# The residual sum of the out projection moved from VectorE to TensorE and ScalarE, one scan per unit in the last sequence, and a shifted schedule, in a fused Mamba and mixture-of-experts kernel

### What does this kernel compute?

```python
def _mamba_block(x, ...):
    xn = layernorm(x) * ln_g + ln_b
    u, z = split(xn @ W_in)
    u2 = silu(causal_conv(u, conv_w) + conv_b)
    x_dbl = u2 @ W_xp                     # dt_lo, Bm, Cm
    dt = softplus(dt_lo @ W_dt + b_dt)
    A = -exp(A_log)
    def step(h, inp):                     # lax.scan over the 512 tokens, h is (channels, 16 states)
        dt_t, B_t, C_t, u_t = inp
        dA = exp(dt_t[..., None] * A)
        h = dA * h + (dt_t * u_t)[..., None] * B_t[:, None, :]
        return (h, einsum('ben,bn->be', h, C_t))
    y = (ys + u2 * D_param) * silu(z)
    return x + res_scale * (y @ W_out)

x = x + _mamba_block(_layernorm(x))
x = x + _ffn(_layernorm(x))   # (silu(x@sw1+sb1)*(x@sw3+sb3)) @ sw2 + sb2, plus two of eight
                              # gelu experts per token chosen by its index, averaged
```

### Which lines change?

1. Out projection: a product of the identity by `xin` opens the PSUM group of `wo`, so the bank holds the residual sum; `w_out` is scaled by `res_scale` once beforehand. The sum on VectorE (`wo` in its tables) is gone: `ln2` takes its statistics from the PSUM bank, and ScalarE copies the bank to `x1`. The last job's `xn2` reads the bank too.
2. The sum, transposition and store of sequence 0's second stage (`fo0` to `fo2`, `fo`, `bt`, `store`) move from units 31 to 38 to units 39 to 42.
3. In sequence 3 the first token of each half has decay zero, by `dt` set to 1e32 there; `dt_at` keeps the true value, and the state carried over is multiplied by its decay in `h_end` and added into the first column of the drive on GpSimd. So one scan instruction takes a unit's 1,024 columns where its two decay rows are neighbours (13 of 16 units). ScalarE's copies of zeros into the decays are gone.
4. `hot` products: twelve go at unit 14, eight come at unit 57, and five and four in the closing list. The sums of units 61 and 62 into `yacc` change places in order.

```diff
 EARLY = {
-           10: [("hot", 8)], 11: [("hot", 8)], 12: [("bias", 0)], 13: [("z0", 1), ("z1", 1)], 14: [("hot", 12)]},
-    "DVE": {0: [("tr1", 1)]},
+           10: [("hot", 8)], 11: [("hot", 8)], 12: [("bias", 0)], 13: [("z0", 1), ("z1", 1)],
+           39: [("fo0", 0), ("fo1", 0), ("fo2", 0)], 41: [("bt", 0)]},
+    "DVE": {0: [("tr1", 1)], 42: [("bt", 0)]},
...
 FFN = {
-    "PE": {4: ["wo"], 8: ["tr2"], 10: ["s0", "s1"], 11: ["g0", "g1"], 13: ["eu0", "eu1"], 15: ["fo0"],
-           16: ["fo1", "fo2"], 21: ["bt"]},
-    "ACT": {7: ["xn2"], 8: ["tr2"], 10: ["s"], 12: ["g"], 14: ["eu"], 17: ["fo"]},
-    "DVE": {-8: ["y0"], 0: ["y1"], 5: ["wo", "ln2"], 22: ["bt"]},
+    "PE": {4: ["wo"], 8: ["tr2"], 10: ["s0", "s1"], 11: ["g0", "g1"], 13: ["eu0", "eu1"], 16: ["fo0", "fo1", "fo2"], 21: ["bt"]},
+    "ACT": {5: ["wo"], 7: ["xn2"], 8: ["tr2"], 10: ["s"], 12: ["g"], 14: ["eu"], 17: ["fo"]},
+    "DVE": {-8: ["y0"], 0: ["y1"], 5: ["ln2"], 22: ["bt"]},
...
 TAIL = {
-           8: [("eu0", 2), ("eu1", 2)], 9: [("wo", 3)], 10: [("fo0", 2)], 11: [("fo1", 2), ("fo2", 2)], 12: [("tr2", 3)],
+           8: [("eu0", 2), ("eu1", 2)], 9: [("hot", 8), ("wo", 3)], 10: [("fo0", 2)], 11: [("fo1", 2), ("fo2", 2)], 12: [("tr2", 3)],
...
 LAST = {
-    "PE": [("acc", 3), ("wo", 4), ("fo0", 3), ("fo1", 3), ("fo2", 3), ("tr2", 4), ("sh", 4), ("gh", 4), ("eh", 4), ("bt", 3),
+    "PE": [("acc", 3), ("wo", 4), ("fo0", 3), ("fo1", 3), ("fo2", 3), ("hot", 5), ("tr2", 4), ("hot", 4), ("sh", 4), ("gh", 4), ("eh", 4), ("bt", 3),
            ("fo0", 4), ("fo1", 4), ("fo2", 4), ("bt", 4)],
-    "ACT": [("fo", 3), ("tr2", 4), ("sh", 4), ("gelu", 4), ("eh", 4), ("fo", 4), ("store", 4)],
-    "DVE": [("y3", 3), ("wo", 4), ("ln2", 4), ("xn2", 4), ("gh", 4), ("bt", 3), ("bt", 4)],
+    "ACT": [("wo", 4), ("fo", 3), ("tr2", 4), ("sh", 4), ("gelu", 4), ("eh", 4), ("fo", 4), ("store", 4)],
+    "DVE": [("y3", 3), ("ln2", 4), ("xn2", 4), ("gh", 4), ("bt", 3), ("bt", 4)],
...
         def weigh(eng, on, b, hf):
...
+            out, in0, in1, cuts = wdt[:, b % 2, hf], dt[:, b % 2, hf], u2[:, b % 2, hf], stretches(b)
+            if cuts:
+                out, in0, in1 = (v.rearrange("p (s t) -> p s t", s=cuts) for v in (out, in0, in1))
+                on.tensor_tensor(out=out[:, :, 0], in0=dt_at[:, hf, 0:cuts], in1=in1[:, :, 0], op=ALU.mult)
+                out, in0, in1 = out[:, :, 1:], in0[:, :, 1:], in1[:, :, 1:]
...
+                if t0:
+                    link(ins)
+                    firsts = range(N * LATE, N * LATE + length(LATE) * (hf + 1))
+                    pool.wait_ge(end_ok, sum(not on_pool(i) for i in firsts))
+                    pool.wait_ge(end_pool_ok, sum(on_pool(i) for i in firsts))
+                    at = by_state(drive[:, g % DRIVES], states)[:, :, 0]
+                    ins = tt(out=at, in0=at, in1=h_end[:, hf, n0:n0 + states], op=ALU.add)
+                ins.then_inc(drive_ok, 1)
...
+                elif s == "wo":
+                    m, k = full(s, b)
+                    cs = slice(chunks(b).start, chunks(b).stop)
+                    act.wait_ge(stat2_ok, chunks_to(b))
+                    if 1 <= b <= LATE:
+                        act.wait_ge(x1b_ok, b)
+                        act.wait_ge(xn2_ok, chunks_to(b - 1))
+                    fn(x1[:, cs, :].rearrange("p c d -> p (c d)"), m[:, tokens_of(b)], ACT.Identity).then_inc(x1_ok, 1)
...
                 elif s == "wo":
...
+                    mm(m[:, tokens_of(b)], ident[:, :], xin[:, seq, cs].rearrange("p c d -> p (c d)"), start=True, stop=False)
+                    for hf in range(HALF):
+                        pe.wait_ge(yg_ok, 2 * (b + 1) if b < JOBS - 1 else 2 * b + hf + 1)
                         for c in chunks(b):
-                            for hf in range(HALF):
-                                ins = mm(m[:, c * D:(c + 1) * D], yg[:, hf, c * 128:(c + 1) * 128], w_out[:, hf, :],
-                                         start=(hf == 0), stop=(hf == 1))
+                            ins = mm(m[:, c * D:(c + 1) * D], yg[:, hf, c * 128:(c + 1) * 128], w_out[:, hf, :],
+                                     start=False, stop=(hf == 1 and c == chunks(b).stop - 1))
                     ins.then_inc(filled, 1)
...
+                    if merged(g) and together:
+                        dve.wait_ge(decay_ok, 2 * g + 2)
+                        src = decay[:, at:at + 2].rearrange("p k t -> p (k t)")
+                        v.tensor_tensor_scan(h_sb[:, :, :].rearrange("p k t -> p (k t)") if on_pool(g) else src, src,
+                                             drive[:, g % DRIVES].rearrange("p k t -> p (k t)"), 0.0,
+                                             ALU.mult, ALU.add).then_inc(scan_ok, 2)
...
-                        for i in range(2):
-                            n, at = n0 + 2 * k + i, slice(T // 2 * i, T // 2 * i + T // 2)
-                            ins = v.tensor_tensor_scan(hs_row[k][:, at], kept(r)[:, at], drive[:, g % DRIVES, k, at],
-                                                       h_end[:, hf, n:n + 1], ALU.mult, ALU.add)
-                        ins.then_inc(scan_ok, 1)
...
-                elif s == "wo":
...
-                    v.scalar_tensor_tensor(out=x1[:, cs, :].rearrange("p c d -> p (c d)"), in0=m[:, at], scalar=rs_col[:, :],
-                                           in1=xin[:, b, cs].rearrange("p c d -> p (c d)"),
-                                           op0=ALU.mult, op1=ALU.add).then_inc(x1_ok, 1)
-                    dve.wait_ge(x1_ok, j + 1)
-                    dve.sem_inc(freed[k], 1)
                 elif s == "ln2":
-                    stats(x1, stat2, mv2, stat2_ok, mv2_ok, seq_of(b), chunks(b), chunks_to(b - 1))
+                    stats(full("wo", b)[0][:, :].rearrange("p (c d) -> p c d", c=CH), stat2, mv2, stat2_ok, mv2_ok, seq_of(b), chunks(b), chunks_to(b - 1))
```

More of the change, by code:

```diff
@@ L36 @@
 LEAD = 2
+MERGED = N * LATE
+FLOOR, RESET = 1e-28, 1e32
 ON_POOL, LATE_POOL = (1, 5, 10, 13), (1, 5, 9, 13)
@@ L56 @@
     "PE": {0: [("dt1", 0)], 4: [("cols2", 0)], 5: [("tr1", 2)], 9: [("tr1", 3)],
-           10: [("hot", 8)], 11: [("hot", 8)], 12: [("bias", 0)], 13: [("z0", 1), ("z1", 1)], 14: [("hot", 12)]},
-    "DVE": {0: [("tr1", 1)]},
+           10: [("hot", 8)], 11: [("hot", 8)], 12: [("bias", 0)], 13: [("z0", 1), ("z1", 1)],
+           39: [("fo0", 0), ("fo1", 0), ("fo2", 0)], 41: [("bt", 0)]},
+    "DVE": {0: [("tr1", 1)], 42: [("bt", 0)]},
     "ACT": {1: [("sp1", 0)], 3: [("u", 1)], 4: [("cols2", 0)], 5: [("tr1", 2), ("diag", 0)], 9: [("tr1", 3)], 11: [("xres", 0)],
-            12: [("bias", 0)], 13: [("e2h", 0)], 14: [("z", 1)], 16: [("xres", 1)], 33: [("xres", 2)], 48: [("xres", 3)]},
-    "POOL": {2: [("wdt1", 0)]}, "SP": {},
+            12: [("bias", 0)], 13: [("e2h", 0)], 14: [("z", 1)], 16: [("xres", 1)], 33: [("xres", 2)], 40: [("fo", 0)], 48: [("xres", 3)]},
+    "POOL": {2: [("wdt1", 0)], 43: [("x1b", 1)]}, "SP": {42: [("store", 0)]},
 }
+MOVED = [(s, 0) for s in ("fo0", "fo1", "fo2", "bt", "fo", "store")] + [("x1b", 1), ("y0", 0)]
 PROJ = {
@@ L156, in early_half, with merged, stretches @@
     return slice(at, at + T // 2)
+def merged(g):
+    return g >= MERGED
+def stretches(b):
+    return 0 if not merged(N * b) else 2 if b == LATE else 1
 def tokens_of(j):
@@ L166, in added_after @@
         return []
+    if g == UNITS - 2:
+        return [g - 1, g]
     return [g, g - 1] if g % length(g // N) and on_pool(g - 1) else [g]
@@ L186, in order @@
                 behind += [(s, c) for s in FFN[engine].get(u - N * (c + 1), [])
-                           if (c < LATE - 2 or s not in ("bt", "store")) and (s, c) != ("y0", 0)]
+                           if (c < LATE - 2 or s not in ("bt", "store")) and (s, c) not in MOVED]
         yield from behind + ahead if engine in ("PE", "ACT") else ahead + behind
@@ L267, in build @@
         drive = sb("drive", [128, DRIVES, 2, T])
-        h_end = sb("h_end", [128, HALF, N])
+        h_end, decay_at = sb("h_end", [128, HALF, N]), sb("decay_at", [128, HALF, N])
+        dt_at, reset = sb("dt_at", [128, HALF, 2]), sb("reset", [128, 2])
         hc = sb("hc", [128, HCS, 2, T])
@@ L332, in weigh @@
                 eng.wait_ge(scan_ok, 2 * (N * (b - 2) + PAIRS * (hf + 1)))
[L333 removed]
+            out, in0, in1, cuts = wdt[:, b % 2, hf], dt[:, b % 2, hf], u2[:, b % 2, hf], stretches(b)
[3 more added lines that the diff above has]
+                out, in0, in1 = out[:, :, 1:], in0[:, :, 1:], in1[:, :, 1:]
+            on.tensor_tensor(out=out, in0=in0, in1=in1, op=ALU.mult).then_inc(wdt_ok, 1)
         def store(eng, j, jj):
@@ L443, in _ @@
             nc.gpsimd.memset(zeros[:, :], 0.0)
+            nc.gpsimd.memset(reset[:, :], RESET)
             link(nc.gpsimd.memset(ident[:, :], 0.0))
@@ L458, in unit @@
                 size = 2 * T // states
-                nc.gpsimd.tensor_tensor(out=by_state(drive[:, g % DRIVES], states),
```

(87 more changed lines are left out.)

14 lines of the change are left out of this document (2 added, 12 removed), and 4 rows, old and new, of the table TAIL.

### What does the profiler show before the change?

The page is one execution under the profiler, slowest core; times in us unless marked ns, Lnnn a source line. Parts: engine busy times, 40 slices in busy tenths (PEclk is TensorE's granted clock), DMA queues, the critical chain, the costliest instruction groups (busy, mean ns, idle before and its releaser), DMA issues.

```text
span 278.5 us, 3236 instructions
## 1 busy us (share of the span) xinstructions
PE 249.3 (90%) x914; PEld 147.6 (53%) x914; DVE 243.0 (87%) x348; ACT 203.6 (73%) x358; POOL 222.4 (80%) x138
## 2 busy tenths in 40 slices
PE   6896998999999995999999978799986895998984
PEld 5772443456644532435544533255874493777873
DVE  4879999999989899999899699999899998979511
ACT  2457778997885839998888179999948989577042
POOL 5373999999979899899999867999799999842110
PEclk9999999999999999799999999999999898899978
DMA  6748994268890000968910014788601000001001
GB/s 149 172 119 264 374 386 184 68 242 254 303 344 8 0 9 15 272 226 308 313 75 2 0 47 150 219 319 270 251 0 38 0 4 1 0 0 38 0 4 38
DMA packets 25376, 38.06 MB, mean 137 GB/s; under 512 B 1727, under 2 KB 8692, under 8 KB 25358
## 3 DMA queue, kind: packets, MB, share of 16 engines
q1 hardware_dynamic: 25104, 37.72, 41.6%
q0 software_dynamic: 96, 0.07, 0.2%
q10 hardware_dynamic: 158, 0.07, 0.1%
HBM read 36.54 MB, written 1.31 MB: 136 GB/s over the span
## 4 chain that ended last, share of the span: by engine, by line
PE 56%; DVE 16%; ACT 14%; issue 7%; POOL 5%; DMA 1%; SPq 0%; DVEq 0%; ACTq 0%
PE yacc L818 26%; PE bank L871 7%; DVE decay L1068 5%; ACT decay L572 3%; ACT decay L564 3%; POOL drive L459 2%; PE yacc L834 2%; DVE h_sb L1068 2%; PE bank L898 2%; PE bank L984 2%; DVE h_sb L1073 2%; PE bank L925 2%; PE bank L878 2%; PE yacc L812 2%; ACT he L769 2%
## 5 line engine op out<-in xcount | busy, mean ns | idle before, releaser
L459 POOL TENSOR_TENSOR drive<-wdt,bcbc 128x1024 f32<-128x1024 f32 x63 | 147.6, 2371 | 12.5 <-DVE decay L1068 5.9
L1068 DVE TENSOR_TENSOR_SCAN decay<-decay,drive 128x512 f32<-128x512 f32 x82 | 95.9, 1213 | 1.4 <-ACT decay L564 1.1
L818 PE MATMUL yacc<-hc,ident 128*128 128x512 f32 (+1 forms) x240 | 92.8, 518 | 3.9 <-DVE hc L1107 1.8
L564 ACT ACTIVATE decay<-dt,a_neg 128x512 f32<-128x512 f32 x96 | 61.9, 680 | 16.9 <-DVE hc L1102 8.4
L818 PEld LDWEIGHTS yacc<-hc,ident 128*128 128x128 f32 x240 | 45.3, 195 | 40.7 <-issue 31.5
L1102 DVE TENSOR_TENSOR hc<-decay,bcbc 128x1024 f32<-128x1024 f32 x37 | 45.3, 1224 | 1.1
L472 POOL TENSOR_TENSOR hcp<-h_sb,bcbc 128x1024 f32<-128x1024 f32 x16 | 37.9, 2368 | 8.3 <-DVE h_sb L1068 4.0
L1068 DVE TENSOR_TENSOR_SCAN h_sb<-decay,drive 128x512 f32<-128x512 f32 x28 | 32.6, 1206 | 0.0
L572 ACT ACTIVATE decay<-dt,a_neg 128x255 f32<-128x255 f32 (+1 forms) x64 | 27.0, 460 | 6.0 <-DVE hc L1102 4.2
L818 PE MATMUL yacc<-hcp,ident 128*128 128x512 f32 (+1 forms) x80 | 30.1, 507 | 0.0
L549 ACT ACT_TABLE_LOAD x18 | 23.1, 1283 | 1.5
(11 more groups left out here) (154 smaller groups left out, 334.5 us busy)
## 6 DMA issues: line engine op xcount, KB each, us to landing
bcbc<-bc_scratch SPq DMA_DIRECT2D x64, 512.0 KB, 6.9
xin<-in_L_attn_x_dram SPq DMA_DIRECT2D x8, 128.0 KB, 3.6
w_e<-in_L_ffn_w_dram SPq DMA_DIRECT2D x2, 512.0 KB
out_dram<-res SPq DMA_DIRECT2D x6, 128.0 KB, 2.4
w_s<-in_L_ffn_sw_dram SPq DMA_DIRECT2D x3, 128.0 KB
w_in<-in_L_attn_W_in_dram SPq DMA_DIRECT2D x1, 256.0 KB, 3.9
bc_scratch<-small SPq DMA_DIRECT2D x4, 64.0 KB, 1.6
out_dram<-res SPq DMA_DIRECT2D x3, 64.0 KB, 2.1
```

The lines of the kernel that those rows point to most:

```text
L459: nc.gpsimd.tensor_tensor(out=by_state(drive[:, g % DRIVES], states), in0=wdt[:, b % 2, hf, t0:t0 + size].unsqueeze(1).broadcast_to([128, ...
L564: fn(kept(r), dt[:, b % 2, hf, :], ACT.Exp, scale=a_neg[:, hf, n:n + 1]).then_inc(decay_ok, 1)
L818: ins = mm(y, ident[:, :], by_state(product(g), states)[:, i], start=(first and i == 0), stop=(last and i == states - 1))
L1068: v.tensor_tensor_scan(hs_row[k], kept(r), drive[:, g % DRIVES, k], 0.0, ALU.mult, ALU.add).then_inc(scan_ok, 1)
```

### How long did it take before?

| what | value |
|---|---|
| median of three runs | 280.46 us (277.98 to 280.85) |
| profiled execution's own time | 280.34 us |
| span of the profiled execution | 278.5 us |
| granted TensorE clock, mean | 0.971 |
| PE (TensorE matmul) busy | 249.3 us, 90% |
| DVE (VectorE) busy | 243.0 us, 87% |
| POOL (GpSimd) busy | 222.4 us, 80% |
| ACT (ScalarE) busy | 203.6 us, 73% |

### Faster or slower?

Change in run time: -3.0%.

| | before | changed kernel |
|---|---|---|
| median | 280.36 us (277.98 to 280.85, 4 runs) | 271.08 us (270.70 to 272.89, 4 runs) |
| span of the profiled execution | 278.5 us | 268.9 us |
| granted TensorE clock, mean of that execution | 0.971 | 0.986 |

The ratio is 0.970, 95% interval 0.963 to 0.977. On another chip the changed kernel took 272.01 us beside 282.11, ratio 0.968 (0.960 to 0.975).

What follows compares the result with a forecast made beforehand. The prediction took VectorE to bound most of the last sequence. It summed 3 us (scans), 1 (residual sum), 0.6 (closing chain) and 0.4 (moved FFN sum) to 5 us gained, so 275.4 us, range 271.5 to 279.2.

Steps and rivals of the forecast that it cites:

- VectorE bounds most of the last sequence: From 200 us on, VectorE was taken as the limit, so time taken from it there should pay in part.
- Scans worth 7.5 us of VectorE and 3 of time: Last sequence: single scans of 1,024 columns, put at 2.17 us each, save 7.5 us of VectorE; 3 us gained.
- GpSimd's eight small sums: Last sequence: a small sum behind each of eight drives, about 0.3 us each, where GpSimd has slack.
- The residual sum worth 1 us over three sequences: Out projections: VectorE sheds 0.74 us for each of three sequences, TensorE and ScalarE take it over; 1 us gained.
- 0.6 in the closing chain: Closing chain: the residual sum's 0.49 us on VectorE and its hand-over go entirely; 0.6 us gained.
- The moved FFN sum: Sequence 0's final sum, moved later, thins a crowded stretch; 0.4 us gained, a guess.
- The rival of the forecast: Last 16 units: TensorE and GpSimd set the pace, scans' saving becomes waiting, added work costs; about 284 us, chance 0.06 slower.

### Why was the prediction right in direction and half in size?

It forecast 275.4 us, in 271.5 to 279.2, and faster by over 1% with a chance of 0.74. The kernel came to 271.08 us: faster, but 9.3 us where 5 were forecast, and with its median just under the range (0.970 of the 280.46 it started from would be 272.0, just inside).

The times of stages below are between starts of rows on VectorE in the profiled executions. Unit 48 is the start of the last sequence, unit 56 that of the second half of its tokens; the last gate is `y3`, the last sum the one into `res` at the end.

The main cause: in this kernel it is TensorE that ends VectorE's long waits, at the gates and the out projections, and the change reordered what TensorE has to do in front of them; a part of the gain went with a higher granted clock. Four edits of the kernel before, each alone, show it:

- Without the twelve products by zero at unit 14, with the first product of the FFN sum behind the gate's sum and sequence 0's sum moved, the kernel took 277.0 us beside 281.2 (ratio 0.990). Three waits of 0.83, 0.84 and 0.92 us at the gate `y1` and the 3.1 us for the out projection were gone, for one new wait of 2.0.
- With the residual sum on TensorE and ScalarE, and ScalarE's gelus left where they were, it took 277.3 beside 282.1 (ratio 0.984), the largest part. Some 2.6 us of it, in its profiled execution, is a clock that did not fall, worked out below.
- With the entry of the expert gelus in ScalarE's table one unit earlier it took 278.2 beside 280.7 (ratio 0.989), as TensorE waited 0.33 us for a PSUM bank and not 3.00, and had full clock behind that wait.
- With the single scans it took 281.6 beside 281.2 (ratio 1.004): nothing.

By their ratios the first three are worth 2.9, 4.4 and 3.1 us, more than the 9.3 of the whole: they overlap, as the entry is worth only about 1 us once the rest is in place.

The steps, one by one:

- "VectorE bounds most of the last sequence", read from its 28.9 of 30 and 22.8 of 26 us busy. This is the step that failed. The single scans alone brought nothing, and the whole change without them took 271.6 beside 272.0 with them. VectorE was busy most of the time and still waited for another engine at each gate, 4.5 us in four waits from 190 to 275 us. The Trainium skill, Perfetto Trace Analysis, section Identifying the Most-Contended Engine, names the engine of highest occupancy as the one to optimize first and judges TensorE's headroom by its FLOP rate (MFU) and its weight loads. By the shares recorded here, VectorE at 87% beside 53% for the weight loads, that would have been VectorE (no MFU stands in a row); in this case it led astray, as 2.7 us taken from VectorE in the last sequence brought nothing that the times show.
- Scans worth 7.5 us of VectorE and 3 of time. The size was off too: 1,024 columns took 2.29 us, not 2.17, and the four scans of 256 columns that they replace took 2.67 together, start to end, not four times 0.737, as neighbours overlap. That makes 7 x 0.04 + 6 x 0.38 + 2 x 0.34 = 3.2 us of VectorE. Of the time, 0.1 to 0.6 in the traces of the whole with and without them.
- GpSimd's eight small sums, put at 0.3 us each with slack to take them. They took 0.20 us each, and VectorE waited at most 0.4 us at a time for a drive.
- The residual sum worth 1 us over three sequences and 0.6 in the closing chain. Alone it brought 4.4 us by its ratio. In sequences 0 and 1 it brought nothing: VectorE waited 4.9 us for the two out projections where it had waited 3.1. Units 0 to 47 took 0.6 us longer, but that was lost ahead of unit 14, before the first out projection. In sequence 2 it brought 0.87 us (units 48 to 55 in 30.58 for 31.45), and 0.6 from unit 56 to the last gate (33.58 against 34.20, both with the gelus early). Behind the last gate the mechanism held, with 0.4 and not 0.6: 12.83 us with the sum moved and 13.25 without, both at full clock. Most of the rest of its gain went with the clock, below.
- The nine products by zero in the closing list, which the forecast left out of its sum, took 0.9 us there (13.72 for 12.82). Together with the eight at unit 57 they cost 0.3 to 0.7 us from unit 56 to the last sum.
- The moved FFN sum worth 0.4 us, "a guess". The schedule brought 2.9 us by its ratio and 4.0 in its trace: 1.6 by the products by zero that went, 1.3 by the moved sum, 1.0 by the next sequence's first product one unit later. The forecast priced only the second of the three.
- The gelus' entry and the clock were not in the sum at all. In the profiled execution of before the clock was granted at half, 0.50, near 112 us and from 214.8 to 218.2, 235.3 to 238.7 and 266.0 to 269.4 us. The changed kernel has the first two as well, but full clock from 214 to 268 us. Behind the last gate the half clock cost 14.93 - 13.25 = 1.7 us; from unit 56 to the last gate about 0.9, an estimate (36.93 less 35.44 of the sum alone at full clock, less the sum's own 0.6). The entry, with the sum in place, brought 35.44 - 33.58 = 1.9 us there; with the whole change in place only 0.6 to 1.1 (33.76 us with the entry put back, 33.17 and 32.70 without).

The parts read from the profiled executions are schedule 4.0, clock 2.6, entry 1.9, sum 0.9 + 0.6 + 0.4 less 0.6 lost early, scans up to 0.6, less 0.9 for the closing products: together 9.5 of the 9.9 us between first scan and last sum. They were measured beside different kernels, and the entry shrinks to about 1 in the whole, so part of that agreement is luck.

The rival of the forecast, slower at 284 us if TensorE and GpSimd set the pace, had its premise half right: TensorE did end the waits, and the scans' saving did turn into waiting, while GpSimd cost little. It came out faster all the same, as the other edits took away more waiting than the added products put in.

The clock, over all executions: 27 of the kernel before have a mean of 0.973, 28 of the kernels with the sum on TensorE 0.985. Within the kernel before an execution was 1.25 us shorter for each 0.01 of clock, so by this estimate some 1.5 us of the 9.3 went with it. Why the clock was higher was not shown: with the sum alone TensorE stood still for the same 3.0 us, in front of the out projection at unit 57, as in the kernel before, and no half clock followed.

### What carries over to other kernels?

Find who ends the waits of the busiest engine before taking work from it; if each is ended by the same other engine, reorder that one's queue first, so that what a gate needs runs ahead of what nobody waits for. Look for work that stands just in front of what a wait needs and could as well stand behind it, as one unit's difference shows for `fo0` of sequence 1 (1.0 us in its trace) and the gelus (2.5 us alone, about 1 in the whole): each brought more than merging the scans of thirteen units. Price a chain of small instructions by start to end of the row of them, not by their mean duration times their number.

### What did the runs show of the hardware that was not expected?

- Back-to-back scans on VectorE overlap in the records: two of 512 columns (1.21 us each) took 2.33 us start to end, four of 256 (0.74 each) 2.67, and one of 1,024 took 2.29. Merging two into one saves 0.04 us, merging four 0.38.
- A scan over two neighbouring PSUM banks in one instruction ran at the same rate as in one: 2.29 us for 1,024 columns, 1.21 for 512.
- TensorE's clock was granted at 0.50 or 1.00 and fell for 3.4 us at a time, at places that differed from trace to trace: near 112, 215, 235 and 266 us in the kernel before, near 112, 164 and 236 with the single scans alone, near 28 and 113 with the sum alone. The mean clock of the kernel before ranged from 0.961 to 0.991. The Trainium skill, TensorE: Matmul & The Clock Gate, section What's actually happening, states two levels, 1.2 and 2.4 GHz; the traces agree, with 0.50 and 1.00 and nothing between.
- TensorE had stood still for 2.9 us shortly ahead of the fall at 112 us and for 3.0 us ahead of that at 235, but ahead of that at 266 for only 0.7 and 0.6 us. The same 3.0 us were followed by no fall with the sum alone.
- What a fall costs depends on where it lies. Units 48 to 55 took 31.45 us with one and 31.46 without, in the kernel before and in that with only the gelus' entry moved. Units 0 to 47, the same work in both, took 169.12 us with one and 170.59 with two. Behind the last gate one cost 1.7 us.
- Products by zero placed to keep TensorE busy near the end did not change the clock there (1.00 with and without). The nine behind the last gate took 0.9 us.
